# Writing out the first ten and last seven steps of a pipelined two-layer graph kernel, engine by engine

## The chip, the cores and the metric

The kernel runs on one core of a Trainium2 chip. The metric is the device time of one execution in microseconds (us). TensorE (PE), VectorE (DVE), ScalarE (ACT), GpSimd (POOL) and SyncE (SP, which issues the DMAs here) each work through their own instructions in order, and wait for one another through semaphores.

## The reference, cut to what matters

There are 32 graphs of 256 nodes with 256 features, with one adjacency matrix for all of them. Each graph passes through an attention layer with 8 heads and then an aggregation layer. Both start with a layer norm and a ReLU and add their result to the input.

```
h = relu(layernorm(x))
q, k, v = h @ Wq.T + bq, h @ Wk.T + bk, h @ Wv.T + bv        # 8 heads of 32
scores = q @ k.T / sqrt(32);  scores[adj == 0] = -inf
x = x + (softmax(scores) @ v) @ Wo.T + bo
h = relu(layernorm(x))
x = x + deg * (h @ Wi.T + b) + adj @ (h @ Wj.T)               # deg: row sums of adj
```

## The kernel before

One graph is one unit of work. Its 256 nodes are two tiles of 128 partitions. Most products on TensorE are made in three passes over a high and a low part of each operand, so every operand that feeds one is made twice: ScalarE writes the high part (names with `_hi`), VectorE what is left (names with `_lo`). This holds for the six weight matrices too, which is part of the setup.

A graph goes through these tasks, each a small function with the waits it needs. `statistics_1` (DVE), `rsqrt_1` and `norm_1` (POOL) make the normalised input `XN`. `turn_input` (PE) transposes it, `input_hi` and `input_lo` make `HT`. `project_q`, `project_k` and `project_v` (PE) follow, with `q_hi`, `k_hi` (ACT) and `q_lo`, `k_lo`, `copy_v` (DVE) behind them. `scores` (PE) comes in two halves of four heads. For each head `row_minima` (DVE, line 405) adds the mask and takes the minima, and `exps` (ACT, line 307) takes the exponentials; a pair of heads is transposed by `turn_probs` (PE) and copied by `copy_probs` (ACT, line 316). `weigh` (PE) applies them to V; the denominators are spread and turned beside it, and `normalise` (DVE) divides. `attended_hi` (ACT), `attended_lo` (POOL), `project_out` (PE) and `add_input` (DVE) end the first layer. In the second layer `statistics_2` (DVE), `rsqrt_2` and `norm_2` (POOL, line 264) make `XN2`; `turn_hidden` (PE), `hidden_hi` (ACT) and `hidden_lo` (DVE) make `GT`; `neighbours` and `own` (PE) multiply it by two weight matrices (`MJ`, `MIB`), `aggregate` (PE) applies the adjacency, `add_own` and `add_aggregate` (DVE) add up, and `store` (SP) writes the graph out.

The order on each engine is written by hand in a function `step`: a list of tasks, each with an offset that says for which graph it is done. In step g, PE transposes the input of graph g + 1 and aggregates graph g - 6, so about seven graphs are in flight, and 41 steps (-3 to 37) make the 32 graphs. Steps 11 to 28 are a loop of nine passes with two steps each; the others are the same function, unrolled with the tasks of graphs that don't exist left out. The setup stands in front of the steps or is called out of the middle of one: after `q_hi` of graph 0 ScalarE makes the high parts of four weights in a row, and after `q_lo` of graph 0 VectorE makes their low parts and `deg_bias`. TensorE starts with 24 multiplications of zeros (`WARM_UP`, line 575), for which nothing is loaded. Scores, transposes and products share the eight PSUM banks, and `bank_read` holds a TensorE task back until the bank it writes has been read.

Of the kernel before, what the change touches and what calls it, by code (L numbers as in the profile page):

```python
# [17 lines left out]
def graph_layers(nc, x, qk_weights, other_weights, biases, bias_rows, adjacency, ident, out):  # L18
# [13 lines left out]
    with ExitStack() as ctx:  # L32
# [115 lines left out]
        def pipeline(eng, step):  # L148
            def at_number(g):
                return lambda k: (g + k, (g + k) // 2, (g + k) % 2) if 0 <= g + k < B else None  # L150
# [6 lines left out]
            for g in range(-AHEAD, first):  # L157
                step(at_number(g))
# [20 lines left out]
        def _(sp):  # L179
# [32 lines left out]
            pipeline(sp, step)  # L212
# [5 lines left out]
        def _(pool):  # L218
# [66 lines left out]
            pipeline(pool, step)  # L285
# [3 lines left out]
        def _(act):  # L289

            act.wait_ge(qk_loaded, N_DMA * 2)
            act.activation(wk[:, 0], wk_raw, ACT.Copy).then_inc(hi_ok, 1)
            act.wait_ge(setup_dve, 2)
            act.activation(wq[:, 0], wq_scaled[:], ACT.Copy).then_inc(hi_ok, 1)

            def other_weights_hi():
                act.wait_ge(rest_loaded, N_DMA * 2)
                for w, raw in ((wv, wv_raw), (wo, wo_raw), (wi, wi_raw), (wj, wj_raw)):
                    act.activation(w[:, 0], raw, ACT.Copy).then_inc(hi_ok, 1)
# [24 lines left out]
            def q_hi(n, half, p):  # L324
                act.wait_ge(q_mm, n + 1)
# [5 lines left out]
                if is_first(n):  # L331
                    other_weights_hi()
# [61 lines left out]
            pipeline(act, step)  # L394
# [405 lines left out]
```

## Time and profile before

| | before |
|---|---|
| median of the three timed runs | 595.18 us (593.82 to 595.25) |
| profiled execution, its own time | 593.39 us |
| its span, first to last instruction | 591.5 us |
| PE busy | 562.3 us, 95% |
| ACT busy | 524.9 us, 89% |
| DVE busy | 478.4 us, 81% |
| POOL busy | 339.2 us, 57% |
| mean granted TensorE clock | 0.991 |

The span is what an instruction sees; 1.9 us of the execution's own time lie around it. The clock is given as a share of 2.4 GHz, so 0.50 is 1.2 GHz. Busy shares are means over the whole span, while the change touches its first and last tenths, so the rows below are cut by stage. Names of tiles are without the buffer's number. A product of 128x256 over 12 matmuls is one `project_*`, `neighbours` or `own` task. In the rows, `XN` and `X` stand for the tiles of both layers (`XN2` and `X1` too).

### The profile page before, as it was taken

The numbers are of one execution on the slowest core, as the hardware profiler recorded it, in microseconds if no ns is written. First come the engines' busy times: TensorE is split into PE (matmuls) and PEld (weight loads), VectorE is DVE, ScalarE is ACT, GpSimd is POOL, SyncE is SP. The second block draws the span as 40 slices with busy tenths as digits, with TensorE's granted clock in tenths as the row PEclk, the third lists the DMA queues.
The fourth block names the chain that finished last, engine by engine and source line by source line (L and its number), as shares of the span: only waits on it lengthen the run. The fifth ranks groups of instructions, "written<-read, shape, count | busy, mean of one in ns | idle before, by whom it ended". The sixth has DMA issues, their size and how long they took to land.

```text
span 591.5 us, 22899 instructions
## 1 busy us (share of the span) xinstructions
PE 562.3 (95%) x7984; PEld 493.7 (83%) x7984; DVE 478.4 (81%) x1775; ACT 524.9 (89%) x1479; POOL 339.2 (57%) x357
## 2 busy tenths in 40 slices
PE   7678999999999999999999999999999999999974
PEld 7567888888998888889888888988888899887864
DVE  5777888888898888889888888988888889887752
ACT  2599999999999999999999999999999999999940
POOL 6533656766555676555567756555775655544442
PEclk9899999999999999999999999999999999999997
DMA  6201101111110111111101111110111111001101
GB/s 226 90 2 38 38 12 47 56 56 54 57 56 19 34 53 53 53 53 53 33 20 53 53 53 53 53 37 16 53 53 54 57 55 38 26 14 39 55 19 36
DMA packets 28693, 28.44 MB, mean 48 GB/s; under 512 B 1760, under 2 KB 28512, under 8 KB 28640
## 3 DMA queue, kind: packets, MB, share of 16 engines
q1 hardware_dynamic: 28640, 27.73, 15.1%
q8 instruction: 34, 0.56, 0.4%
q14 instruction: 19, 0.16, 0.1%
HBM read 19.34 MB, written 8.39 MB: 47 GB/s over the span
## 4 chain that ended last, share of the span: by engine, by line
PE 85%; DVE 6%; issue 4%; POOL 2%; ACT 1%; POOLq 0%; DVEq 0%; ACTq 0%
PE banks L591 31%; PE banks L584 14%; PE banks L682 10%; PE banks L661 9%; PE banks L694 9%; PE banks L606 5%; PE banks L738 5%; DVE PR L405 2%; PE banks L575 1%; POOL XN L264 1%; DVE bn L422 1%; POOL rs L256 0%; ACT PT L316 0%; DVE X L512 0%; POOL OT L248 0%
## 5 line engine op out<-in xcount | busy, mean ns | idle before, releaser
L307 ACT ACTIVATE PR<-PR,MN 128x256 f32<-128x256 f32 x512 | 254.4, 505 | 1.2 <-DVE MN L405 1.1
L405 DVE CUSTOM_DVE_ANT_0 PR<-banks,mask 128x256 f32<-128x256 f32 x512 | 183.9, 420 | 16.0 <-PE banks L661 14.9
L316 ACT ACTIVATE PT<-banks 128x1024 f32<-128x1024 f32 x128 | 127.6, 1025 | 1.2 <-PE banks L682 1.0
L254 POOL TENSOR_SCALAR ve<-mv 128x2 f32<-128x2 f32 x32 | 7.3, 229 | 166.5 <-DVE mv L429 166.5
L307 ACT ACTIVATION_READ_ACCUMULATOR PR<-PR,MN 128x1 f32 x512 | 101.2, 198 | 0.0
L682 PE MATMUL banks<-idn,PR 64*128 64x64 f32 x2048 | 81.8, 224 | 2.2 <-issue 2.0
L264 POOL TENSOR_SCALAR XN<-X,mv,rs 128x256 f32<-128x256 f32 x64 | 78.2, 1232 | 8.0 <-POOL rs L256 8.0
L235 POOL TENSOR_SCALAR XN<-X,mv,rs 128x256 f32<-128x256 f32 x64 | 79.8, 1258 | 0.7 <-POOL rs L227 0.7
L682 PEld LDWEIGHTS banks<-idn,PR 64*128 64x128 f32 x2048 | 71.7, 139 | 7.7 <-issue 3.2
L661 PEld LDWEIGHTS banks<-K,Q 32*128 32x128 f32 x1536 | 50.5, 184 | 23.9 <-ACT PT L316 8.7
L661 PE MATMUL banks<-K,Q 32*128 32x256 f32 x1536 | 62.9, 293 | 6.1 <-DVE MN L405 5.0
L694 PE MATMUL banks<-PT,V 128*32 128x256 f32 x1024 | 68.5, 385 | 0.0
L248 POOL TENSOR_TENSOR OT<-OF,OT 128x512 fp32r<-128x512 f32 x32 | 41.6, 1300 | 46.0 <-ACT OT L358 46.0
L584 PE MATMUL banks<-HT,w_k 128*128 128x256 f32 x384 | 51.3, 284 | 6.9 <-DVE HT L411 6.9
L591 PE MATMUL banks<-w_j,GT 128*128 128x256 f32 x384 | 55.5, 295 | 1.5 <-DVE GT L522 1.5
L522 DVE SCALAR_TENSOR_TENSOR GT<-banks,GT 128x256 fp32r<-128x256 f32 x64 | 24.2, 420 | 40.2 <-ACT GT L364 40.2
L591 PE MATMUL banks<-w_i,GT 128*128 128x256 f32 x384 | 55.1, 294 | 0.0
L591 PE MATMUL banks<-w_o,OT 128*128 128x256 f32 x384 | 53.2, 288 | 1.9 <-POOL OT L248 1.9
L584 PEld LDWEIGHTS banks<-HT,w_k 128*128 128x128 f32 x384 | 48.2, 193 | 7.4 <-DVE HT L411 5.5
L591 PEld LDWEIGHTS banks<-w_j,GT 128*128 128x128 f32 x384 | 48.7, 193 | 6.1 <-DVE GT L522 2.1
L591 PEld LDWEIGHTS banks<-w_o,OT 128*128 128x128 f32 x384 | 46.8, 188 | 6.3 <-POOL OT L248 2.3
L422 DVE BATCH_NORM_STATS2 bn<-X 128x6 f32<-128x256 f32 x128 | 47.9, 416 | 4.5 <-DMA X<-in_x 3.4
(65 smaller groups left out, 1031.1 us busy)
## 6 DMA issues: line engine op xcount, KB each, us to landing
X<-in_x SPq DMA_DIRECT2D x32, 256.0 KB, 3.5
XB<-in_x SPq DMA_DIRECT2D x32, 256.0 KB, 2.8
out<-other_raw SPq DMA_DIRECT2D x32, 256.0 KB, 2.9
other_raw<-in_other_weights SPq DMA_DIRECT2D x1, 1024.0 KB, 7.3
qk_raw<-in_qk_weights SPq DMA_DIRECT2D x1, 512.0 KB, 3.7
adj_both<-in_adjacency SPq DMA_DIRECT2D x1, 512.0 KB, 4.4
rows<-in_bias_rows SPq DMA_DIRECT2D x1, 384.0 KB, 8.0
idn<-in_ident SPq DMA_DIRECT2D x1, 64.0 KB, 3.5
```

Source lines behind the costliest of these rows:

```text
L235: last = pool.tensor_scalar(XN[p][:, t], X[p][:, t], mv1[p][:, t, 0:1], rs1[p][:, t:t + 1], ALU.subtract, ALU.mult)
L248: pool.tensor_tensor(OT[p][:, 1], OF[p][:], OT[p][:, 0].bitcast(F32), ALU.subtract).then_inc(ot_ok, 1)
L264: last = pool.tensor_scalar(XN2[p][:, t], X1[p][:, t], mv2[p][:, t, 0:1], rs2[p][:, t:t + 1], ALU.subtract, ALU.mult)
L307: last = act.activation(PR[p][:, h, t], PR[p][:, h, t], ACT.Exp, scale=-1.0, bias=MN[p][:, h, t:t + 1], accum_out=DEN[p][:, h, t:t + 1])
L316: act.activation(PT[p][:, u], T_ps[u].rearrange("p g h n -> p g (h n)"), ACT.Copy).then_inc(pt_ok, 1)
L405: last = dve.tensor_tensor_reduce(out=PR[p][:, h, t], in0=S_ps[h][:, t], in1=mask[:, t], scale=1.0, scalar=3e38, op0=ALU.add, op1=ALU.min, ...
L422: last = dve.bn_stats(bn[p][:, t], src[p][:, t])
L584: last = pe.matmul(dst[c], w[:, u, k, P * c:P * c + P], src[:, v, :, k].rearrange("p g t i -> p g (t i)"), start=(n == 0), stop=(n == FC * ...
L591: last = pe.matmul(dst[:, t], block(u, k, t), w[:, v, k], start=(n == 0), stop=(n == FC * len(PASSES) - 1))
L661: last = pe.matmul(S_ps[HC * c + a][:, t], Q[p][rows_a, u, c, P * t:P * t + P], K[p][rows_a, v, c], start=(i == 0), stop=(i == len(PASSES) ...
L682: last = pe.transpose(T_ps[u][:, g, h % 2, at_col:at_col + P // 2], PR[p][rows_g, h, t, P * k:P * k + P], idn[rows_g, rows_g])
L694: last = pe.matmul(O_ps[HD * a:HD * a + HD, c].rearrange("p (t g i) -> p t g i", t=TT, g=2), V[p][:, k, HD * h:HD * h + HD], PT[p][:, h // ...
```

## The change

Three things change. First, the steps -3 to 6 and 31 to 37 are no longer made by `step`: each engine gets two functions, `opening` and `closing`, which list the tasks one by one in an order of their own; steps 7 to 30 with the loop stay as they are. Second, the setup is cut into single tasks with semaphores of their own, which stand between other tasks. Third, VectorE gets functions `norm_1` and `norm_2`, used for `norm_1` of graphs 0 and 1 and `norm_2` of graph 31; `rsqrt_1` and `rsqrt_2` stay on POOL, and so do the normalisations of all other graphs.

```
-            pipeline(dve, step)
+            def norm_1(n, half, p):
+                dve.wait_ge(rs1_ok, n + 1)
+                for t in range(TT):
+                    last = dve.tensor_scalar(XN[p][:, t], X[p][:, t], mv1[p][:, t, 0:1], rs1[p][:, t:t + 1],
+                                             ALU.subtract, ALU.mult)
+                last.then_inc(xn1_ok, 1)
...
+            def weight_lo(name, w, raw):
+                dve.wait_ge(w_hi[name], 1)
+                dve.tensor_tensor(w[:, 1], raw, w[:, 0].bitcast(F32), ALU.subtract).then_inc(w_lo[name], 1)
...
+            def opening():
+                run(statistics_1, graph(0))
+                scale_query_weight()
+                run(norm_1, graph(0))
...
+                run(row_minima, graph(0), 3)
+                degrees()
+                run(input_lo, graph(2))
+                degree_bias()
+                run(k_lo, graph(1))
+                run(row_minima, graph(0), 4)
...
+            pipeline(dve, opening, step, closing)
```

On TensorE the opening brings `project_q(0)` ahead of `project_k(0)`, `project_k(1)` ahead of `project_v(0)` and `scores(0, 1)` ahead of `project_k(2)`; the end of the closing is this:

```
+            def closing():
...
+                run(weigh, graph(B - 1), 1)
+                run(neighbours, graph(B - 2))
+                run(project_out, graph(B - 1))
+                run(own, graph(B - 2))
+                run(turn_hidden, graph(B - 1))
+                run(aggregate, graph(B - 2))
+                run(neighbours, graph(B - 1))
+                run(own, graph(B - 1))
+                run(aggregate, graph(B - 1))
```

Before, `aggregate` of graph 30 stands ahead of `turn_hidden` of graph 31; the rest of this list is the same.

The first place is VectorE near the start, from the low part of the first `HT` on. Here `bn1` and `mv1` are the statistics of layer one, `w_v` to `w_j` the low parts of the weights, `PR` the scores of a head; the number behind a name is the buffer, which is the graph's number modulo 2. Before:

```order
L411 SCALAR_TENSOR_TENSOR HT_0<-banks,HT_0 128x512
L422 BN_STATS bn1_0<-X_0 128x6 x2
L429 BN_AGGR mv1_0<-bn1_0 128x2 x2
L416 SCALAR_TENSOR_TENSOR K_0<-banks,bias_cols,K_0 128x256 x2
L416 SCALAR_TENSOR_TENSOR Q_0<-banks,bq_s,Q_0 128x256 x2
L465 TENSOR_TENSOR w_v<-other_raw,w_v 128x512
L465 TENSOR_TENSOR w_o<-other_raw,w_o 128x512
L465 TENSOR_TENSOR w_i<-other_raw,w_i 128x512
L465 TENSOR_TENSOR w_j<-other_raw,w_j 128x512
L469 TENSOR_SCALAR deg_bias<-rows,deg 128x256 x2
L411 SCALAR_TENSOR_TENSOR HT_1<-banks,HT_1 128x512
L422 BN_STATS bn1_1<-X_1 128x6 x2
```

The change, from the same instruction on:

```order
L678 SCALAR_TENSOR_TENSOR HT_0<-banks,HT_0 128x512
L689 BN_STATS bn1_1<-X_1 128x6 x2
L696 BN_AGGR mv1_1<-bn1_1 128x2 x2
L734 TENSOR_SCALAR mask<-adj_f 128x512
L689 BN_STATS bn1_0<-X_0 128x6 x2
L696 BN_AGGR mv1_0<-bn1_0 128x2 x2
L750 TENSOR_SCALAR XN_1<-X_1,mv1_1,rs1_1 128x256 x2
L683 SCALAR_TENSOR_TENSOR Q_0<-banks,bq_s,Q_0 128x256 x2
L683 SCALAR_TENSOR_TENSOR K_0<-banks,bias_cols,K_0 128x256 x2
L678 SCALAR_TENSOR_TENSOR HT_1<-banks,HT_1 128x512
L722 TENSOR_TENSOR w_v<-other_raw,w_v 128x512
L672 ISA PR_0,MN_0<-banks,mask 128x256
```

The statistics of graph 1 and the mask, which stood ahead of the first `HT`, now stand behind it; the four other weights and `deg_bias` no longer stand between `Q_0` and `HT_1`, only `w_v` follows there, and the first minima (`PR_0`) come two instructions behind `HT_1`.

The second place is ScalarE near the start, again from the first `HT` on. Before:

```order
L322 ACTIVATE HT_0<-banks 128x512
L339 ACTIVATE K_0<-banks,bias_cols 128x256 x2
L329 ACTIVATE Q_0<-banks,bq_s 128x256 x2
L299 ACTIVATE w_v<-other_raw 128x512
L299 ACTIVATE w_o<-other_raw 128x512
L299 ACTIVATE w_i<-other_raw 128x512
L299 ACTIVATE w_j<-other_raw 128x512
L322 ACTIVATE HT_1<-banks 128x512
L339 ACTIVATE K_1<-banks,bias_cols 128x256 x2
L307 ACTIVATE PR_0,DEN_0<-PR_0,MN_0 128x256 x2
```

The change:

```order
L417 ACTIVATE HT_0<-banks 128x512
L390 ACTIVATE w_v<-other_raw 128x512
L426 ACTIVATE Q_0<-banks,bq_s 128x256 x2
L390 ACTIVATE w_o<-other_raw 128x512
L434 ACTIVATE K_0<-banks,bias_cols 128x256 x2
L417 ACTIVATE HT_1<-banks 128x512
L390 ACTIVATE w_j<-other_raw 128x512
L402 ACTIVATE PR_0,DEN_0<-PR_0,MN_0 128x256 x4
L434 ACTIVATE K_1<-banks,bias_cols 128x256 x2
```

The weights stand between the tasks of graph 0, `w_i` comes much later, and the high part of K of graph 1 has moved behind the exponentials of the first two heads.

The third place is the end of VectorE's program: graph 31 has buffer 1, graph 30 buffer 0, and `other_raw` holds `MIB` and `OUT` by then. Before:

```order
L522 SCALAR_TENSOR_TENSOR GT_0<-banks,GT_0 128x4x64 x2
L504 TENSOR_TENSOR OF_1<-banks,RS 128x512
L528 TENSOR_TENSOR MJ_0<-banks,MJ_0 128x512
L512 TENSOR_TENSOR X1_1<-banks,XB_1 128x512
L422 BN_STATS bn2_1<-X1_1 128x6 x2
L429 BN_AGGR mv2_1<-bn2_1 128x2 x2
L534 SCALAR_TENSOR_TENSOR other_raw<-banks,deg,X1B_0 128x256 x2
L543 TENSOR_TENSOR other_raw<-banks,other_raw 128x512
L522 SCALAR_TENSOR_TENSOR GT_1<-banks,GT_1 128x4x64 x2
```

The change:

```order
L813 SCALAR_TENSOR_TENSOR GT_0<-banks,GT_0 128x4x64 x2
L803 TENSOR_TENSOR X1_1<-banks,XB_1 128x512
L689 BN_STATS bn2_1<-X1_1 128x6 x2
L696 BN_AGGR mv2_1<-bn2_1 128x2 x2
L760 TENSOR_SCALAR XN2_1<-X1_1,mv2_1,rs2_1 128x256 x2
L819 TENSOR_TENSOR MJ_0<-banks,MJ_0 128x512
L813 SCALAR_TENSOR_TENSOR GT_1<-banks,GT_1 128x4x64 x2
L827 SCALAR_TENSOR_TENSOR other_raw<-banks,deg,X1B_0 128x256 x2
```

The last normalisation (`XN2_1`) is new here, and the low part of `MJ` and the sums of graph 30 have moved behind it and behind `GT_1`.

## Rows read from the trace of the kernel before

**Rows 1.** Windows of core 0: us from the start, then busy time of each engine, clock.

```profile
25.86:60.19 34.33, 27.97 (x437) 23.45 (x436) 26.59 (x111) 33.30 (x98) 11.63 (x14) 1.00 0.08 25
69.88:86.90 17.02, 17.02 (x250) 14.97 (x249) 14.65 (x56) 16.14 (x46) 10.55 (x11) 1.00 0.12 34
532.00:568.50 36.50, 34.12 (x509) 28.33 (x508) 25.77 (x93) 33.49 (x88) 17.76 (x18) 1.00 0.14 45
```

**Rows 2.** Chain of waits, the first 25 us: start, us, engine, tile and line.

```profile
9.43 0.74 issue
...
11.30 0.70 DVE HT L411
...
12.14 3.08 PE banks L584 x24
...
16.11 0.87 DVE Q L416 x2
...
20.21 0.70 DVE HT L411
```

**Rows 3.** Timeline of all engines to 61 us; in brackets the idle time before.

```profile
4.28 0.75 SPq L195 DMA_DIRECT2D rows<-in_bias_rows  x1
...
6.17 3.90 POOL L235 TENSOR_SCALAR XN<-X,mv,rs 128x256 f32<-128x256 f32 x2 [0.21 <-POOL rs L227]
...
7.27 0.74 DVE L422 BATCH_NORM_STATS2 bn<-X 128x6 f32<-128x256 f32 x2
8.16 0.25 DVE L429 BATCH_NORM_AGGREGATE mv<-bn 128x2 f32<-128x6 f32 x2
...
9.09 0.58 DVE L458 TENSOR_SCALAR mask<-adj_f 128x512 f32<-128x512 f32 x1
...
12.92 0.75 DVE L422 BATCH_NORM_STATS2 bn<-X 128x6 f32<-128x256 f32 x2 [0.93 <-DMA X<-in_x]
...
20.96 2.93 PE L584 MATMUL banks<-HT,w_k 128*128 128x256 f32 x12 [5.37 <-DVE HT L411]
...
23.93 0.84 ACT L339 ACTIVATE K<-banks,bias_cols 128x256 fp32r<-128x256 f32 x2 [5.29 <-PE banks L584]
...
25.04 0.42 DVE L405 CUSTOM_DVE_ANT_0 PR<-banks,mask 128x256 f32<-128x256 f32 x1 [3.08 <-PE banks L661]
...
25.86 0.51 ACT L307 ACTIVATE PR<-PR,MN 128x256 f32<-128x256 f32 x1 [1.09 <-DVE MN L405]
...
60.19 1.03 ACT L316 ACTIVATE PT<-banks 128x1024 f32<-128x1024 f32 x1
```

**Rows 4.** Chain of waits, the last 60 us, columns as in the second group.

```profile
532.00 3.03 PE banks L591 x24
535.03 0.94 PE banks L738 x8
...
575.48 0.73 POOL rs L256
...
580.97 5.49 PE banks L591 x24
586.46 0.92 PE banks L738 x5
```

**Rows 5.** Timeline of PE, 574 to 580 us.

```profile
579.02 0.47 PE L606 MATMUL banks<-idn,XN 64*128 64x64 f32 x8 [3.62 <-POOL XN L264]
```

**Rows 6.** Windows of core 0, two stretches of 1 us, columns as in the first group.

```profile
20.00:21.00 1.00, 0.04 (x1) 0.04 (x1) 0.97 (x3) 0.00 (x0) 0.00 (x0) 0.76 0.95 329
580.00:581.00 1.00, 0.03 (x1) 0.04 (x1) 0.76 (x2) 0.12 (x1) 0.11 (x1) 0.65 0.00 0
```

**Rows 7.** Groups of instructions: line, tiles, shapes, count, busy us, mean ns.

```profile
L469 DVE TENSOR_SCALAR deg_bias<-rows,deg 128x256 f32<-128x256 f32 x2 | 0.6, 340 | 0.0
L264 POOL TENSOR_SCALAR XN<-X,mv,rs 128x256 f32<-128x256 f32 x64 | 78.2, 1232 | 8.0 <-POOL rs L256 8.0
```

**Rows 8.** DMA issues: count, KB each, median us from issue to landing.

```profile
rows<-in_bias_rows SPq DMA_DIRECT2D x1, 384.0 KB, 8.0
```

More of the change, by code:

```diff
@@ L146, in stand_alone, with graph, pipeline @@
             eng.sem_inc(passed, 1)
[L148 removed]
+        def graph(n):
+            return n, n // 2, n % 2
+        def pipeline(eng, opening, step, closing):
             def at_number(g):
[L150 removed]
+                return lambda k: graph(g + k) if 0 <= g + k < B else None
             def at_register(i, base):
@@ L156, in pipeline @@
             pairs = (B - AHEAD - first) // 2
-            for g in range(-AHEAD, first):
+            opening()
+            for g in range(OPENING - AHEAD, first):
                 step(at_number(g))
@@ L161, in pipeline @@
                 step(at_register(i, first + 1))
-            for g in range(first + 2 * pairs, B + BEHIND):
+            for g in range(first + 2 * pairs, B + BEHIND - CLOSING):
                 step(at_number(g))
+            closing()
         def run(task, graph, *args):
@@ L288, in _, with weight_hi @@
+            pipeline(pool, opening, step, closing)
         @block.scalar
         def _(act):
[L291 to L299, printed above, removed]
+            def weight_hi(name, w, raw, loaded):
+                act.wait_ge(loaded, 2 * N_DMA)
+                act.activation(w[:, 0], raw, ACT.Copy).then_inc(w_hi[name], 1)
@@ L397, in _ @@
+            pipeline(act, opening, step, closing)
         @block.vector
@@ L430, in statistics, with statistics_1 @@
                 last.then_inc(ok, 1)
-            def statistics_1(n, half, p, early=False):
-                if is_early(n) and not early:
-                    return
+            def statistics_1(n, half, p):
                 dve.wait_ge(x_loaded[p], N_DMA * (half + 1))
@@ L473, in input_lo, with norm_2 @@
+            def norm_2(n, half, p):
+                dve.wait_ge(rs2_ok, n + 1)
+                dve.wait_ge(xn2_ok, n)
+                wait(dve, gt_mm, n - 1)
+                for t in range(TT):
+                    last = dve.tensor_scalar(XN2[p][:, t], X1[p][:, t], mv2[p][:, t, 0:1], rs2[p][:, t:t + 1],
+                                             ALU.subtract, ALU.mult)
+                last.then_inc(xn2_ok, 1)
             def input_lo(n, half, p):
@@ L765 @@
+            pipeline(pe, opening, step, closing)
 def kernel(x, adj, L0_gnn_Wq, L0_gnn_bq, L0_gnn_Wk, L0_gnn_bk, L0_gnn_Wv, L0_gnn_bv, L0_gnn_Wo, L0_gnn_bo,
```

658 lines of the change are left out of this document (616 added, 42 removed).

## The prediction

> **What bounds the kernel now.** I read the windows by stage first, then the chain of waits at both ends, then the timeline around each long wait. In the middle TensorE is the bound: one step takes 17.02 us and TensorE is busy in all of it, ScalarE in 16.14 [rows 1]. 32 such steps are 545 us, so some 47 us of the span of 591.5 are opening and end, and the change touches only these; steps 7 to 30 stay.
>
> In the opening the bound is first latency, then ScalarE. TensorE's zeros end at 9.43 and it waits 0.74 us for the first normalised input, which GpSimd took 3.90 us for [rows 2, 3]. Both projections of graph 0 are done at 12.14 + 3.08 = 15.22. Then comes the large hole: VectorE makes `q_lo` until 16.98, and after it three low parts of weights it has no use for yet, so `input_lo` of graph 1 starts at 20.21. TensorE is idle for 5.37 us before `project_k(1)` at 20.96, and that product takes 2.93 us because the clock has fallen to 1.2 GHz meanwhile [rows 2, 3, 6]. The first minima start at 25.04, the first exponentials at 25.86. From there to the first `copy_probs` of graph 2 at 60.19, ScalarE is busy in 33.30 of 34.33 us, TensorE in only 27.97 [rows 1, 3]. So when the exponentials start decides when TensorE becomes the bound, behind 60 us.
>
> At the end TensorE is busy in 34.12 of the 36.50 us to 568.5, by which time graph 31 is nearly weighed [rows 1]. What follows is one chain. The last `rs2` is done at 575.48 + 0.73 = 576.21, GpSimd normalises, and TensorE starts `turn_hidden(31)` at 579.02 after 3.62 us of nothing. The clock falls again behind it, and the last two products and the aggregation run from 580.97 to 587.38 at 1.2 GHz [rows 4 to 6].
>
> **The change, part by part.** *First input.* A VectorE pass over 128x256 with a scalar per partition takes 0.34 us, the pair 0.60 (that of `deg_bias`, the nearest row) [rows 7]. VectorE's `norm_1(0)` would end near 6.7. TensorE then waits for its zeros alone, and starts at 9.45: 0.74 earlier. Everything up to `input_lo(0)`, which ended at 11.30 + 0.70 = 12.00, ends at 11.26.
>
> *VectorE to the first minima.* Behind it stand, in the new order, `statistics_1(1)` (7.27 to 8.41: 1.14), the mask (0.58), `statistics_1(2)` (1.14), `norm_1(1)` (0.60), `q_lo` and `k_lo` (0.87 each), `input_lo(1)` (0.70) and the low part of `w_v` (0.70 taken, by `input_lo` of the same size) [rows 2, 3, 7]. 11.26 + 6.60 = 17.86. `scores(0, 0)` starts after `k_lo`, at 16.46, and takes about 1 us, so it is done. From the first minima to the first exponentials it is 0.82 [rows 3]: they start at 18.7 instead of 25.86. Three things must be there in time. The X of graph 2 must be loaded at 12.98; before, asked for only after 10.07, it landed at 12.92, and now it is asked for at 6.7, so I count no wait. `input_hi(1)` needs `norm_1(1)` (14.72), eight transposes and one pass, and is done near 16, before 16.46. ScalarE's `w_v` waits for the load of the other weights and rows: 4.28 + 8.0 = 12.3 [rows 3, 8], while `project_q(0)`, which `q_hi` behind it waits for, ends near 12.9. That load was hidden before; now each microsecond that it comes after 12.4 delays `q_hi`, and X of graph 2 now competes with it.
>
> *ScalarE to `copy_probs(2, 0)`.* The same tasks stand there, and `k_hi(1)` as well (at most 0.84 [rows 3]), which was done earlier before; `w_i` comes behind. 18.7 + 33.30 + 0.84 = 52.84 if ScalarE never waits, against 60.19: 7.35 less. I take 7.0, with 0.35 left for waits. The best case is 8: the allowances above come out shorter. The worst comes from what VectorE now does between minima: two statistics (1.14 each), `degrees` (about 0.6, as the mask) and `deg_bias` (0.60). I cost them at nothing because a head of exponentials keeps ScalarE about 1 us and the minima of one keep VectorE about 0.7, so that VectorE gains 0.3 per head over some sixteen heads. Without that cover they cost 3.5 together, and 3.5 of the gain would be left. TensorE has 34.33 - 27.97 = 6.36 us to spare in the stretch and receives one product more, some 1.5; it does not become the bound. From there on both kernels do the same products, so the opening hands 7.0 us on to step 7. Graph 1's low parts and the halved clock at 21 us are inside this sum.
>
> *Steps 31 to 37.* Up to the last `weigh` TensorE does the same work in a slightly different order. It idled 36.50 - 34.12 = 2.4 us there [rows 1], and the new order keeps the waits that I can name: `scores(31, 0)` still stands directly behind `neighbours(28)`, and `project_out(30)` still follows `neighbours(29)` and needs GpSimd. I count 0, with 1.5 us either way.
>
> *The last normalisation.* From the end of `rs2` to `turn_hidden(31)` it was 579.02 - 576.21 = 2.81 us [rows 4, 5]. On VectorE it is 0.05 to start, 0.60, and 0.05 to TensorE: 0.70. The gain is 2.1; with two passes at 0.42, as the minima's [rows 3], it would be 1.9. Nobody is kept waiting by it: `neighbours_lo(30)` behind it is 0.7 us, and `hidden_lo(31)` needs ScalarE first.
> GpSimd's pass over the same shape takes 1.232 us, 3.6 times VectorE's 0.340 [rows 7]. The Trainium skill speaks against this edit: GPSIMD Engine Reference, section Engine selection, has GpSimd roughly at line rate for one input, so the move would save nothing and the sum would be 9.4. The trace disagrees, by these 1.232 and 0.340 us.
>
> *The clock at the end.* `aggregate(30)` now comes behind `turn_hidden(31)` and waits for `neighbours_lo(30)`, so it runs shortly before `neighbours(31)`. TensorE's longest silence shrinks: it went quiet at 579.02 - 3.62 = 575.40, will do so one aggregation (0.94) earlier, at 574.46, and starts `turn_hidden(31)` at 576.21 + 0.70 = 576.91, which is 2.45 us instead of 3.62 [rows 4, 5]. If the clock stays up, the last three tasks take 3.03 + 0.94 = 3.97 us, as at 532, instead of 587.38 - 580.97 = 6.41 [rows 4]: 2.4 less.
>
> **Sum.** 7.0 + 2.1 + 2.4 = 11.5. Against the profiled execution's own 593.39 that is 581.9. The median of the three runs, 595.18, stands 1.8 above that execution; from it the result would be 583.7. I forecast the middle, **582.8**, with a range of its own of 580 to 585. All times below are on this footing.
>
> **Rivals.** *The clock falls at the end all the same.* It fell between 20 and 21 us, in a silence of 5.37 us, and between 580 and 581, after 3.62 us of nothing, eight transposes and another wait [rows 3, 5, 6]. The new stretch has an aggregation in its middle and shorter silences; no row shows a silence of 2.45 us, so either can be. Then 2.4 are lost: 585.2. [...]
>
> *Waits in the opening take the place of the hole.* Either VectorE's inserted work starves ScalarE (3.5), or GpSimd is late: its new list puts `norm_1(5)` (2.46 by its two passes [rows 7]) and a sum ahead of `attended_lo(1)`, which `project_out(1)` waits for. By my times that is covered by about 1 us. For it speak the in-order queues and a late load; against it that TensorE has 6 us to spare. 3.5 lost: 586.3.
>
> *Slower.* The loop could settle in another phase. Each engine enters step 7 with another lead, and if one wait of 0.48 us in each of the 24 unchanged steps came of it, 11.5 us would be gone; above that the kernel is slower, at 0.6 us it is 597. The place would be `weigh(n, 1)`, which waits for the last `copy_probs`. Against it: ScalarE needs only 16.14 of each 17.02 us [rows 1] and makes up a late start by 0.9 per step.
>
> **Chances.** Forecast 0.56; clock falls 0.20; waits in the opening 0.15; the skill's GpSimd rate, at 584.9, 0.03; slower 0.04; nothing much, because a wait I have not seen eats all, 0.02. Half a microsecond of each is uncertain, and the order of the end adds 1.5 either way, so a range of **579.5 to 588** leaves out less than 2 in 10. No change means within 0.3%, about 1.8 us, what a measurement of this kernel can tell: faster 0.93, same 0.03, slower 0.04.
>
> **What would show it.** Right: first exponentials near 18.7; no window before 60 us with a clock below 1.00; `copy_probs(2, 0)` near 53; steps of 17.02 in the loop; `XN2` on VectorE in about 0.6 and the last `neighbours` and `own` in about 3.0. Wrong: VectorE waiting for a load at 13 us, ScalarE idle by over 1 us between 19 and 53, an opening that ends less than 5 us earlier, or the clock at 0.50 in the last ten microseconds. The forecast fails most if the first exponentials come late, because every microsecond there is one at the end.

## The result, and the profile after

| | before | after |
|---|---|---|
| median, us | 595.21 (593.82 to 595.31, 4 runs) | 588.11 (586.85 to 589.32, 4 runs) |
| profiled execution, us | 593.39 | 588.36 |
| its span, us | 591.5 | 586.6 |

The ratio is 0.9886, 95% interval 0.986 to 0.9911: faster by 7.1 us on the medians, by 5.0 between the two profiled executions. The forecast was 582.8 and its range ended at 588.0. The change is faster, and by about half of what was forecast. The interval leaves no doubt of the sign; of the 2.1 us between the two readings, 1.8 are that the profiled execution before was faster than the median of its kernel.

The profiles of this kernel can be laid beside each other by one ScalarE instruction that stands once in each graph, `copy_denominators(n)` (tile `RS`). Its start, before and after: graph 0 at 44.67 and 40.14, graph 25 at 472.22 and 466.54, graph 31 at 567.57 and 563.17; the spans end at 591.5 and 586.6. So in these two profiles the opening gained 4.5 (at graph 0) to 5.7 (at graph 25) where 7.0 were forecast, the loop kept it (5.58 at graph 1, 5.68 at graph 25), graphs 25 to 31 gave back 1.28, and the end brought 0.50 where 4.5 were forecast.

Opening, timeline of the changed kernel (columns as in [rows 3]):

```profile
12.94 0.75 DVE L689 BATCH_NORM_STATS2 bn<-X 128x6 f32<-128x256 f32 x2 [0.85 <-DMA X<-in_x]
14.01 0.70 DVE L750 TENSOR_SCALAR XN<-X,mv,rs 128x256 f32<-128x256 f32 x2
...
10.88 1.60 PE L1065 MATMUL banks<-HT,w_q 128*128 128x256 f32 x12 [1.51 <-DVE HT L678]
14.86 0.47 PE L1087 MATMUL banks<-idn,XN 64*128 64x64 f32 x8 [1.02 <-DVE XN L750]
17.03 1.65 PE L1142 MATMUL banks<-K,Q 32*128 32x256 f32 x24 [1.70 <-DVE HT L678]
18.61 2.93 PE L1065 MATMUL banks<-HT,w_k 128*128 128x256 f32 x12
21.34 2.31 PE L1072 MATMUL banks<-w_v,HT 128*128 128x256 f32 x12
...
19.69 0.51 ACT L402 ACTIVATE PR<-PR,MN 128x256 f32<-128x256 f32 x1 [3.21 <-DVE MN L672]
...
54.63 1.07 ACT L411 ACTIVATE PT<-banks 128x1024 f32<-128x1024 f32 x1
```

The hole of 5.37 us ahead of `project_k(1)` [rows 3] is gone, and two small ones stand in its place, 1.02 and 1.70. The clock fell in the second. Windows of the changed kernel (columns as in [rows 1], the clock is the third number from the right):

```profile
12.00:16.00 4.00, 2.31 (x25) 2.00 (x23) 3.00 (x11) 3.24 (x8) 2.34 (x5) 1.00 0.06 11
16.00:17.00 1.00, 0.00 (x0) 0.00 (x1) 1.00 (x3) 0.48 (x1) 1.00 (x2) 0.57 0.70 230
17.00:20.00 3.00, 2.97 (x30) 2.78 (x31) 1.60 (x8) 0.31 (x1) 1.50 (x1) 0.50 0.08 15
...
22.00:23.00 1.00, 1.00 (x6) 1.00 (x6) 1.00 (x7) 0.49 (x2) 0.63 (x2) 0.52 0.00 0
...
573.00:579.00 6.00, 4.02 (x24) 3.93 (x25) 4.67 (x8) 0.60 (x1) 1.69 (x2) 0.50 0.00 0
```

From 16.1 to 22.9 us TensorE runs at 1.2 GHz: `project_k(1)` takes 2.93 and `project_v(0)` 2.31. ScalarE gets its exponentials at 19.69, not 18.7. The last row shows the same clock again at the end. There the timeline of the changed kernel answers to [rows 4] and [rows 5]:

```profile
571.47 0.72 POOL L296 TENSOR_TENSOR rs<-ve,minus_half 128x2 f32<-128x2 f32 x1
572.16 2.53 POOL L314 TENSOR_TENSOR X1B<-X,deg_bias 128x512 f32<-128x512 f32 x2
...
572.23 2.61 DVE L760 TENSOR_SCALAR XN<-X,mv,rs 128x256 f32<-128x256 f32 x2 [1.27 <-POOL rs L296]
...
574.98 0.69 PE L1087 MATMUL banks<-idn,XN 64*128 64x64 f32 x8 [4.52 <-DVE XN L760]
575.61 2.07 PE L1219 MATMUL banks<-MJ,adjT_r 128*128 128x256 f32 x8
577.48 2.42 PE L1072 MATMUL banks<-w_j,GT 128*128 128x256 f32 x12
```

`norm_2(31)` on VectorE takes 2.61 us, no less than GpSimd's pair took: from the end of `rs2` to `turn_hidden(31)` it is 2.79 us, and was 2.81. In the groups of instructions (busy us, then mean ns of one) the same operation reads:

```profile
L760 DVE TENSOR_SCALAR XN<-X,mv,rs 128x256 f32<-128x256 f32 x2 | 2.6, 1343 | 1.3 <-POOL rs L296 1.3
L750 DVE TENSOR_SCALAR XN<-X,mv,rs 128x256 f32<-128x256 f32 x4 | 1.4, 402 | 0.2 <-POOL rs L265 0.2
```

402 ns at the start of the program, 1343 at its end, where GpSimd runs two sums from the same moment on, each as long as ever. The pair ends at 574.84, 0.15 us behind the second sum, and its first pass ends as far behind the first sum.

### The profile page after: what moved, and what is told of

Read it like the earlier page. It is cut to its first block, busy times and chain, and to the rows that moved or that the text cites. A ratio compares the mean times of both kernels' runs of the same rounds, so it can differ in the third digit from the quotient of the medians.

```text
span 586.6 us, 22899 instructions
## 1 busy us (share of the span) xinstructions
PE 563.1 (96%) x7984; PEld 493.9 (84%) x7984; DVE 481.5 (82%) x1781; ACT 524.6 (89%) x1479; POOL 331.3 (56%) x351
## 4 chain that ended last, share of the span: by engine, by line
PE 83%; DVE 5%; ACT 4%; issue 3%; DVEq 0%; POOL 0%; ACTq 0%; POOLq 0%
PE banks L1072 31%; PE banks L1065 13%; PE banks L1163 10%; PE banks L1175 9%; PE banks L1142 9%; PE banks L1219 5%; PE banks L1087 5%; DVE PR L672 2%; ACT PT L411 2%; ACT PR L402 1%; DVE bn L689 1%; DVE MN L672 0%; DVE XN L760 0%; DVE GT L813 0%; ACT GT L459 0%
## 5 line engine op out<-in xcount | busy, mean ns | idle before, releaser
L304 POOL TENSOR_SCALAR XN<-X,mv,rs 128x256 f32<-128x256 f32 x62 | 75.8, 1232 | 7.8 <-POOL rs L296 7.8
L275 POOL TENSOR_SCALAR XN<-X,mv,rs 128x256 f32<-128x256 f32 x60 | 74.0, 1244 | 0.9 <-POOL rs L265 0.9
L1072 PE MATMUL banks<-w_i,GT 128*128 128x256 f32 x384 | 53.6, 289 | 0.0
L1065 PE MATMUL banks<-HT,w_q 128*128 128x256 f32 x384 | 50.4, 281 | 2.4 <-DVE HT L678 1.5
L1072 PE MATMUL banks<-w_v,HT 128*128 128x256 f32 x384 | 51.5, 283 | 0.1
```

What stands on the lines that cost most here:

```text
L275: last = pool.tensor_scalar(XN[p][:, t], X[p][:, t], mv1[p][:, t, 0:1], rs1[p][:, t:t + 1], ALU.subtract, ALU.mult)
L304: last = pool.tensor_scalar(XN2[p][:, t], X1[p][:, t], mv2[p][:, t, 0:1], rs2[p][:, t:t + 1], ALU.subtract, ALU.mult)
L1065: last = pe.matmul(dst[c], w[:, u, k, P * c:P * c + P], src[:, v, :, k].rearrange("p g t i -> p g (t i)"), start=(n == 0), stop=(n == FC * ...
L1072: last = pe.matmul(dst[:, t], block(u, k, t), w[:, v, k], start=(n == 0), stop=(n == FC * len(PASSES) - 1))
```

## Experiments

The edits are to the changed kernel unless it says otherwise. The columns 0, 25 and 31 are the starts of `copy_denominators` of that graph. "25 to end" is from the start of `copy_denominators(25)` to the end of the span as printed to 0.1 us, "25 to 31" to that of graph 31; the opening is before both. The spans of the profiles differ by the opening as well, so what a change does to the end is read from "25 to end".

| | 0 | 25 | 31 | 25 to 31 | span | 25 to end |
|---|---|---|---|---|---|---|
| before | 44.67 | 472.22 | 567.57 | 95.35 | 591.5 | 119.3 |
| after | 40.14 | 466.54 | 563.17 | 96.63 | 586.6 | 120.1 |
| `e1_pool_clear` | 38.74 | 465.35 | 562.54 | 97.19 | 583.8 | 118.5 |
| `e3_warm_open` | 37.78 | 464.30 | 560.97 | 96.67 | 585.0 | 120.7 |
| `e4_opening_only` | 38.98 | 465.56 | 560.81 | 95.25 | 584.5 | 118.9 |
| `e5_closing_only` | 46.53 | 473.97 | 571.18 | 97.21 | 593.7 | 119.7 |
| `e6_opening_norm` | 40.40 | 466.92 | 562.30 | 95.38 | 583.5 | 116.6 |
| `e7_all_warm` | 39.17 | 465.64 | 560.84 | 95.20 | 580.8 | 115.2 |
| `e8_act_loop_order` | 37.64 | 464.10 | 564.67 | 100.57 | 587.9 | 123.8 |
| `e9_pe_loop_order` | 38.97 | 465.58 | 566.21 | 100.63 | 592.7 | 127.1 |
| `e10_pairs` | 38.75 | 465.27 | 565.00 | 99.73 | 586.7 | 121.4 |
| `e11_agg_first` | 40.53 | 467.01 | 566.54 | 99.53 | 588.3 | 121.3 |
| `e12_before_warm` | 45.16 | 472.49 | 567.87 | 95.38 | 589.2 | 116.7 |

### GpSimd off the last normalisation

```diff
                 run(norm_2, graph(B - 2))
+                run(add_deg_bias, graph(B - 2))
                 run(attended_lo, graph(B - 1))
                 run(rsqrt_2, graph(B - 1))
-                run(add_deg_bias, graph(B - 2))
+                pool.wait_ge(xn2_ok, B)
                 run(add_deg_bias, graph(B - 1))
```

> The changed kernel, with GpSimd kept off while VectorE normalises graph 31: add_deg_bias(30) stands before attended_lo(31), and add_deg_bias(31) waits until norm_2(31) is done. Theory 1: VectorE's pair took 2.61 us because two add_deg_bias of 1.27 us each ran on GpSimd in the same stretch. Then the pair takes 0.70 to 0.80 us, rs2 to turn_hidden(31) falls from 2.78 to about 0.95, TensorE's last silence from 4.52 to about 2.7, and the span from 586.6 to about 584.7; up to 2 us less still (582.7) if the clock then stays at 1.00, which it did not in the kernel before after a silence of 3.62. Rival: the pair is slow on VectorE by itself at this place (its sources were written just before, or the engine had waited 1.27 us): it stays at 2.3 to 2.6 us and the span within 0.4 of 586.6.

585.86 us (583.99 to 587.87), ratio 0.987 [0.9834, 0.9905]. Timeline of this kernel at the end:

```profile
571.56 0.73 DVE L761 TENSOR_SCALAR XN<-X,mv,rs 128x256 f32<-128x256 f32 x2 [1.27 <-POOL rs L296]
...
572.44 0.46 PE L1088 MATMUL banks<-idn,XN 64*128 64x64 f32 x8 [2.65 <-DVE XN L761]
```

The pair takes 0.73, the silence 2.65 instead of 4.52, and 25 to end falls by 1.6. Theory 1 holds and the rival falls: the place and the sources are the same, only GpSimd's two sums have moved. The clock fell once more (0.52 from 573 to 576), so a shorter silence did not keep it. Of VectorE's other operations not all suffer. In `e6_opening_norm` below, one of these sums runs from 571.85 to 573.12; `add_own(30)`, which reads PSUM as well, runs half beside it, and `add_aggregate(30)` wholly:

```profile
571.63 0.87 DVE L833 SCALAR_TENSOR_TENSOR other_raw<-banks,deg,X1B 128x256 f32<-128x256 f32 x2
571.85 1.27 POOL L320 TENSOR_TENSOR X1B<-X,deg_bias 128x512 f32<-128x512 f32 x1 [0.91 <-issue]
572.53 0.69 DVE L842 TENSOR_TENSOR other_raw<-banks,other_raw 128x512 f32<-128x512 f32 x1
```

They take 0.87 and 0.69, as in the changed kernel, where GpSimd was off by then.

### The clock in the opening

```diff
                 run(project_k, graph(0))
+                fill(3)
                 run(turn_input, graph(1))
+                fill(5)
                 run(scores, graph(0), 0)
...
```

`fill(m)` issues m matmuls of the warm-up's form, zeros into bank 7.

> The changed kernel, with matmuls of zeros into a bank that nobody reads put into TensorE's two gaps of the opening: 3 after project_k(0) and 5 ahead of scores(0, 0). No other instruction moves. Theory 1: the clock fell to 0.50 at 16.4 us because TensorE had stood idle for 1.02 and 1.70 us, and the half clock from 17 to 23 us made k(1) 2.93 and v(0) 2.31 instead of about 1.5 each, which held turn_input(2) and ScalarE (idle for 1.60 us at 22.4). Then the granted clock stays at 1.00 from 10 us on, scores(0, 0) takes about 1.0 instead of 1.65, the first exps start near 19.1 instead of 19.69, copy_probs(2, 0) near 53 instead of 54.63, and the span is 1.5 to 2.5 us shorter (584 to 585). Rival 1: VectorE, 29.54 of 33.81 us busy in that stretch, and ScalarE set the pace, and the half clock is hidden behind them: the clock is 1.00 but copy_probs(2, 0) stays within 0.5 of 54.63. Rival 2: the matmuls of zeros end later than what they wait for and delay turn_input(1) or scores(0, 0): scores(0, 0) starts later than 17.03.

586.98 us (586.33 to 588.97), ratio 0.9895 [0.9866, 0.9924]. Timeline of this kernel:

```profile
14.69 0.46 PE L1091 MATMUL banks<-idn,XN 64*128 64x64 f32 x8 [0.24 <-DVE XN L750]
...
16.85 0.98 PE L1146 MATMUL banks<-K,Q 32*128 32x256 f32 x24 [0.39 <-DVE HT L678]
17.76 1.67 PE L1069 MATMUL banks<-HT,w_k 128*128 128x256 f32 x12
```

One window of it over these products and the next:

```profile
12.00:24.00 12.00, 11.16 (x132) 10.14 (x134) 10.24 (x38) 8.79 (x23) 7.02 (x10) 1.00 0.25 68
```

The clock stays at 1.00, `scores(0, 0)` takes 0.98, the first exponentials start at 18.84, and graph 0's denominators come 2.36 earlier than in the changed kernel's profile, from a first projection at nearly the same time (10.81 and 10.88). So the half clock was not hidden; both rivals fall. That run's end was slower (its `neighbours(31)` and `own(31)` took 2.76 and 2.20 at half clock), which is why the span shows only 1.6.

How often the clock falls there is seen in seven more executions of the same opening, those of the other experiments. From the start of the first projection to `copy_denominators(0)` it is 29.26 in the changed kernel's profile and 29.48 in `e11_agg_first`, with the clock below 0.90 in seven and eight windows of 1 us; 27.59, 27.54, 27.47 and 27.80 in `e1`, `e9`, `e10` and `e6`, with four such windows each; 27.08 and 27.17 in `e4` and `e8`, with none; 26.97 and 27.05 in the two kernels with zeros. The gaps don't tell which it will be: `e4` and `e8` have 1.00 and 1.12 us ahead of `turn_input(1)` and 1.70 ahead of `scores(0, 0)`, like the changed kernel, and `e9` and `e10` next to none and then 2.08 and 1.93. In `e6` the clock fell earlier, within a wait of 3.55 us ahead of the first projection. In `e8_act_loop_order`, where the clock stayed, the timeline is this:

```profile
14.55 0.46 PE L1088 MATMUL banks<-idn,XN 64*128 64x64 f32 x8 [1.12 <-DVE XN L751]
16.72 0.98 PE L1143 MATMUL banks<-K,Q 32*128 32x256 f32 x24 [1.70 <-DVE HT L679]
17.63 1.64 PE L1066 MATMUL banks<-HT,w_k 128*128 128x256 f32 x12
...
18.71 0.51 ACT L403 ACTIVATE PR<-PR,MN 128x256 f32<-128x256 f32 x1 [2.54 <-DVE MN L673]
...
52.14 1.07 ACT L412 ACTIVATE PT<-banks 128x1024 f32<-128x1024 f32 x1
```

First exponentials at 18.71 and `copy_probs(2, 0)` at 52.14: the opening that was forecast, in one execution of the eight, and the one whose first projection started earliest. The first projection itself starts anywhere from 10.47 to 12.60, as the loads land.

### Opening alone, closing alone

```diff
-            for g in range(first + 2 * pairs, B + BEHIND - CLOSING):
+            for g in range(first + 2 * pairs, B + BEHIND):
                 step(at_number(g))
-            closing()
```

> The changed kernel with the opening alone: the last seven steps run by the same lists as all the others, as before the change, and norm_2(31) is GpSimd's again. The trace of the changed kernel reads: opening -5.6, loop 0, closing order +1.5, last normalisation 0, end of the program -0.8. Theory 1 (the closing order loses time by itself): the span is that of the kernel before less 5.6, about 585.9, so a little below the changed kernel (586.6), and the offset stays at -5.6 from step 6 to the end. Theory 2 (the closing order is neutral, and the 1.5 is a lag that another cause, such as the phase in which the loop is left, would bring too): the offset shrinks by 1 to 1.5 between 475 and 541 us in this kernel as well, and the span is about 587.4.

586.18 us (585.55 to 587.51), ratio 0.9875 [0.9849, 0.9901]: as fast as the whole change. Against the kernel before (594.22 beside it) that is 8.0 us on the medians, 5.3 to 9.0 by the interval. For the other half, the five `closing()` lists and VectorE's `norm_2` were put into the kernel before, on each engine like this:

```diff
-            pipeline(pe, step)
+            def closing():
...
+            pipeline(pe, step, closing)
```

> The kernel before with the closing alone: its opening is unchanged, the last seven steps are the written lists, and norm_2(31) is VectorE's. Theory 1 (the closing order loses 1.5 by its own waits, and the end gives 0.8 back): span 591.5 + 0.7 = 592.2, the same waits of TensorE as in the changed kernel (0.99 ahead of scores(31, 0), 1.53 ahead of neighbours(30)), a normalisation pair of about 2.6 us beside GpSimd. Theory 2 (the loss belongs to the meeting of the new opening with the new closing): the span is 590.7 or less and these waits are gone.

595.92 us (594.26 to 596.91, 10 runs), ratio 1.0027 [1.001, 1.0043]: not faster, if anything slower. Its profile is 0.4 us longer than the one before from graph 25 on; it stood 1.9 us behind at graph 0 already, where the instructions are those of the kernel before and the clock fell during the first two projections (2.55 and 2.24 us). Theory 1 holds in both for the end, while the spans missed by 1.4 and 1.5 us, mostly through the opening. With the loop's order the lead stays where it was (6.66 at graph 25, 6.76 at 31); graphs 25 to 31 take 1.3 to 1.9 us longer than before in each of the four kernels with the written lists of TensorE, ScalarE and VectorE as they are (the changed kernel, `e1`, `e3`, `e5`), whichever opening stands ahead. The pair took 2.61 us in the second kernel too, beside GpSimd.

Where the closing order loses is seen from `copy_denominators(25)` to the last silence, in a window of each kernel (columns as in [rows 1]) and in two groups of TensorE's instructions. First the opening alone, the window:

```profile
465.56:568.64 103.08, 99.64 (x1414) 86.53 (x1408) 79.91 (x295) 92.32 (x260) 53.00 (x54) 1.00 0.12 36
```

Its groups (count, busy us, mean ns of one, idle time ahead):

```profile
L1162 PE MATMUL banks<-idn,PR 64*128 64x64 f32 x368 | 14.7, 225 | 0.2 <-issue 0.2
L1218 PE MATMUL banks<-MJ,adjT_r 128*128 128x256 f32 x56 | 7.8, 280 | 0.0
```

The changed kernel, the window:

```profile
466.54:570.45 103.91, 100.08 (x1407) 86.18 (x1400) 77.85 (x290) 92.81 (x260) 51.58 (x52) 1.00 0.12 35
```

Its groups:

```profile
L1163 PE MATMUL banks<-idn,PR 64*128 64x64 f32 x368 | 15.8, 227 | 0.3 <-DVE MN L672 0.3
L1072 PE MATMUL banks<-w_j,GT 128*128 128x256 f32 x84 | 11.8, 290 | 1.5 <-DVE GT L813 1.5
L1219 PE MATMUL banks<-MJ,adjT_r 128*128 128x256 f32 x48 | 7.0, 288 | 0.0
```

The stretch is 0.83 us longer although it holds one aggregation less (0.8 us, which now comes after the silence). TensorE is idle for 3.83 us instead of 3.44: a new wait of 1.5, as `hidden_lo(30)` stands behind `normalise(31)` on VectorE and `neighbours(30)` waits for it, is made up by shorter waits for GpSimd (0.4 instead of 1.9). The rest is in the busy time, 100.08 us instead of 99.64 with one aggregation less. By the groups the same 368 transposes of probabilities take 1.1 us more; but rows of groups that follow each other overlap, so a group's time is not yet a price (see `e10_pairs`).

### Which list loses

Three attempts. In the first two one engine alone goes back to the loop's order, ScalarE in the one and TensorE (`pe`) in the other:

```diff
...
-            pipeline(act, opening, step, closing)
+            pipeline(act, opening, step, None)
```

> The changed kernel with ScalarE's last seven steps by the loop's order, the other engines by their lists. Between copy_denominators(25) and (31) the profiles read: before 95.35, opening alone 95.25, the four kernels with the written closing 96.63 to 97.2. Theory A (ScalarE's order makes the loss: exps stand ahead of spread_reciprocals and copy_probs, which TensorE waits for): 95.3 to 95.6. Theory B (TensorE's order makes it: turn_probs pairs taken apart, and scores(31, 0) and neighbours(30) where VectorE is not ready): 96.5 or more.

> The changed kernel with TensorE's last seven steps by the loop's order, the other engines by their lists. From copy_denominators(25) to (31): Theory A (ScalarE's order makes the loss): 96.5 or more. Theory B (TensorE's order makes it): 95.3 to 95.6. If both stay at 96.5 or more, or both rise above 97.2, the lists can only be judged together.

589.7 and 594.44 us, one run each; 25 to 31 is 100.57 and 100.63. Both theories missed: either mixture is 3.4 to 4.0 us worse than the lists as they are, so an engine's list can only be judged together with the others, and neither run says which of them loses. The third puts the turnings of two pairs of heads back side by side, on top of `e1_pool_clear`, in four places like this one:

```diff
-                run(turn_probs, graph(B - 5), 2)
                 run(aggregate, graph(B - 7))
+                run(turn_probs, graph(B - 5), 2)
                 run(turn_probs, graph(B - 5), 3)
```

> The changed kernel with GpSimd kept off the last normalisation, and in TensorE's closing list turn_probs(n, 2) moved down to stand directly ahead of turn_probs(n, 3) for graphs 27, 29, 30 and 31, as in the loop. From copy_denominators(25) to TensorE's last silence the turning of probabilities took 15.8 us with the written lists and 14.7 with the loop's order, for 368 records each; the rows give 0.64 to 0.71 us for 16 records alone and 1.14 to 1.21 for 32 together. Theory (part of the closing order's loss is these pairs taken apart): 15.0 or less, and that stretch falls from 104.44 to about 103.6; from copy_denominators(25) to the end 117.6 instead of 118.45. Rival (the busy time is only booked differently, the loss sits in the waits for VectorE ahead of scores(31, 0), 1.0 us, and neighbours(30), 1.5 us): the turning falls, the stretch does not, or the later turn_probs(n, 2) makes copy_probs late and the stretch longer.

588.26 us (587.05 to 590.18), ratio 0.9903 [0.9875, 0.9931]. The group of the turning falls from 15.8 to 15.0 us. TensorE as a whole, from graph 25's denominators to its last silence, first in `e1_pool_clear`, then here:

```profile
465.35:569.79 104.44, 100.39 (x1406) 86.28 (x1400) 77.90 (x290) 93.14 (x260) 52.83 (x53) 1.00 0.12 35
...
465.27:572.49 107.22, 100.30 (x1406) 86.14 (x1400) 77.88 (x290) 92.57 (x260) 52.65 (x53) 1.00 0.11 34
```

It is busy for 0.09 us less, not for 0.8, and the stretch is 2.8 us longer. So the rival came true in both halves: most of the 0.8 is a matter of which group a moment is counted in, and `copy_probs` comes late, so that TensorE waits for it. Its waits from 466 to 580 us (what for, us in total, times, longest):

```profile
PE banks L1088 <- ACT PT L412: 1.2, 1, 1.2
...
PE banks L1164 <- ACT PT L412: 1.1, 3, 0.5
```

25 to end is 121.4 instead of 118.5. That taking the pairs apart makes the loss is not shown, and putting them back by itself costs 2.9.

### Filling the last silence

On top of `e10_pairs`, `aggregate(30)` before `turn_hidden(31)`:

```diff
-                run(turn_hidden, graph(B - 1))
                 run(aggregate, graph(B - 2))
+                run(turn_hidden, graph(B - 1))
```

and on VectorE `neighbours_lo(30)` ahead of `add_input(31)`.

> As the run before it, and aggregate(30) moved ahead of turn_hidden(31) on TensorE, with neighbours_lo(30) ahead of add_input(31) on VectorE, so that TensorE's last silence holds 1.1 us of its own work. Theory: aggregate(30) took 1.98 us between turn_hidden(31) and neighbours(31) at half clock; neighbours(31) then waits only for hidden_lo(31), some 1.5 after turn_hidden(31) instead of 2.3, the silence falls from 2.65 to about 1.6, and from copy_denominators(25) to the end it is 0.8 to 1.5 less than in the run before it; the clock still falls, somewhat later. Rival: neighbours_lo(30) delays add_input(31) because MJ comes late from ScalarE, and turn_hidden(31) starts later by as much: no gain.

589.2 us (587.24 to 590.09), ratio 0.9905 [0.9879, 0.9931]; 25 to end 121.3, as without it. Timeline:

```profile
576.71 0.47 PE L1088 MATMUL banks<-idn,XN 64*128 64x64 f32 x8 [1.71 <-DVE XN L761]
578.66 2.10 PE L1073 MATMUL banks<-w_j,GT 128*128 128x256 f32 x12 [1.48 <-DVE GT L814]
580.55 2.73 PE L1073 MATMUL banks<-w_i,GT 128*128 128x256 f32 x12
```

The silence is 1.71 as expected, but `neighbours(31)` starts 1.95 after `turn_hidden(31)`, as it did in `e10_pairs` (1.94), since it waits for VectorE's low part anyway. The clock stays up through both gaps and falls within `neighbours(31)` (0.86 from 579 to 580, 0.50 behind). No gain, though not for the rival's reason: `turn_hidden(31)` starts 10.17 us behind graph 31's denominators here and 10.15 there.

The loop's order at the end, with the normalisation on VectorE, where `aggregate(30)` stands ahead of `turn_hidden(31)` by itself:

```diff
...
                 run(statistics_2, at(-5))
+                if at(-5) is not None and is_last(at(-5)[0]):
+                    run(norm_2, at(-5))
...
                 pool.wait_ge(x1_ok, n + 1)
+                if is_last(n):
+                    pool.wait_ge(xn2_ok, B)
```

> The opening written out, the last seven steps by the loop's order, norm_2(31) on VectorE, and GpSimd's add_deg_bias(31) held back until it is done. From copy_denominators(25) to the end of the span the profiles read: before 119.3, changed kernel 120.1, opening alone 118.9, changed kernel with GpSimd kept off 118.5. Theory 1 (the closing order costs 1.3 to 1.9, VectorE's normalisation is worth 2.0 where GpSimd is off): 118.9 - 2.0 = 116.9, TensorE's silence ahead of turn_hidden(31) 1.6 to 1.8 instead of 3.62, the offset of copy_denominators constant from graph 25 to 31. Rival (the written order is needed for the early normalisation to show, since own(30) and aggregate(30) stand elsewhere in it): 118.4 or more.

585.86 us (584.5 to 586.83), ratio 0.9864 [0.9829, 0.9899]. 25 to end is 116.6 (expected 116.9), 2.4 below the same kernel with GpSimd's normalisation and 1.9 below `e1_pool_clear`, which differs from it by the closing order alone. That 1.9 lies ahead of the last `rs2`: from graph 25's denominators to its end it is 106.2 us in `e1_pool_clear` and 104.0 here. The span of 583.5 comes with a bad opening: the clock fell already at 12 us in that execution.

To it, zeros in all of TensorE's gaps:

```diff
...
+                if is_last(n):
+                    fill(6)
                 pe.wait_ge(xn2_ok, n + 1)
...
                 turn_halves(GT_ps, XN2[p], gt_mm)
+                if is_last(n):
+                    fill(4)
```

> As the run before it (opening written out, loop's order at the end, norm_2(31) on VectorE without GpSimd), with matmuls of zeros that nobody reads in TensorE's gaps: 3 and 5 in the opening, 6 ahead of turn_hidden(31) and 4 behind it. Theory (the clock falls because TensorE stands idle, and what it costs is 1 to 2.3 us in the opening and 1.5 to 2 at the end): granted clock 1.00 from 6 us to the end of TensorE's work, copy_denominators(0) at 37.8 or earlier, neighbours(31) 1.65 and own(31) 1.60 us, 115.4 from copy_denominators(25) to the end, span 580 to 581. Rival: the clock at the end falls for another reason than the gap (it fell in every profile so far, after silences of 2.65 to 4.52 us): neighbours(31) stays at 2.4 to 2.9 us and the span at 582 or more.

582.46 us (581.19 to 584.81, 6 runs), ratio 0.981 [0.978, 0.9839], 11.6 us below the kernel before (594.04 beside it). Timeline at the end:

```profile
570.39 0.46 PE L1099 MATMUL banks<-idn,XN 64*128 64x64 f32 x8 [0.38 <-DVE XN L766]
570.78 1.16 PE L1069 MATMUL banks<-zeros 128*128 128x128 f32 x8
572.47 1.68 PE L1084 MATMUL banks<-w_j,GT 128*128 128x256 f32 x12 [0.53 <-DVE GT L819]
573.99 1.58 PE L1084 MATMUL banks<-w_i,GT 128*128 128x256 f32 x12
```

The window over it:

```profile
560.00:577.00 17.00, 14.67 (x136) 12.82 (x134) 8.27 (x19) 3.51 (x6) 4.73 (x5) 1.00 0.05 17
```

`neighbours(31)` and `own(31)` are at full clock, and 25 to end is 115.2 (expected 115.4). What was expected of `copy_denominators(0)` missed, 39.17 instead of 37.8, because the first projection started at 12.12, with the loads.

Last, the same zeros in the kernel before, 19 in its hole of 5.37 us and 12 and 5 around `turn_hidden(31)`:

```diff
...
             def project_k(n, half, p):
+                if isinstance(n, int) and n == 1:
+                    fill(19)
...
```

> The kernel before, with matmuls of zeros that nobody reads in TensorE's two long silences: 19 ahead of project_k(1) (5.37 us idle there), 12 ahead of turn_hidden(31) (3.62) and 5 behind it (1.48). Everything else stays. Theory 1 (what the clock costs is separate from what the order brings): clock 1.00 at 20 to 24 and at the end, project_k(1) 1.65 instead of 2.93, neighbours(31) and own(31) 1.65 instead of 3.03 and 2.5: span 591.5 - 1.3 - 1.7 = 588.5, with the spread of the loads' landing of about 1 us either way. Rival (the opening of the kernel before is set by VectorE and by loads, so that a faster project_k(1) is hidden): first exps stay near 25.86 and only the end gains, 589.8.

591.09 us (590.64 to 592.37, 5 runs), ratio 0.9951 [0.9935, 0.9967]. At the end it is worth 2.5 us (116.74 against 119.24 from graph 25 on, to the hundredth), more than the 1.7 expected. In the opening `project_k(1)` takes 1.64, but the first exponentials start at 26.33: loads were later, and in that execution the clock was down during the first two projections already (2.22 and 2.57). The profile of `e5_closing_only` has the same opening without zeros and the clock down in the same place (2.55 and 2.24), so the two can be laid beside each other. First `e5`, from the first projection to the first exponentials, then `e12`:

```profile
12.29 2.55 PE L844 MATMUL banks<-HT,w_k 128*128 128x256 f32 x12 [2.54 <-DVE HT L560]
27.72 0.51 ACT L348 ACTIVATE PR<-PR,MN 128x256 f32<-128x256 f32 x1 [1.53 <-DVE MN L554]
...
12.68 2.22 PE L591 MATMUL banks<-HT,w_k 128*128 128x256 f32 x12 [2.46 <-DVE HT L414]
26.33 0.51 ACT L310 ACTIVATE PR<-PR,MN 128x256 f32<-128x256 f32 x1 [1.05 <-DVE MN L408]
```

It is 15.43 us without zeros and 13.65 with them. So the half clock of `project_k(1)`, and of `scores(0, 0)` behind it, was worth 1.8 us in the old opening, in one pair of executions, and the rival, that it is hidden, falls there.

## Why the prediction was wrong

**The opening, 7.0.** The mechanism was right. The part that failed in the profiled execution is "no window before 60 us with a clock below 1.00", and with it `scores(0, 0)` "at 16.46, and takes about 1 us": it started at 17.03, since it also waits for `input_lo(1)`, a wait in its `bank_read` that the working passed over, and took 1.65. The zeros priced what the clock did in that execution at 2.3 us. Where it stayed up, the row came out as forecast, 18.71 in `e8`, and that is partly luck: the first `HT` was done at 10.32 there instead of 11.26, and two waits that the working counted as none took the lead back, 0.94 us for the X of graph 2 and 0.72 ahead of the first minima, behind `scores(0, 0)`. The load is one of the prediction's own signs of being wrong. In the changed kernel it held VectorE for 0.85 us: asked for at 6.77 instead of 10.10, it let VectorE go on at 12.94, and before at 12.92. VectorE's inserted work was indeed covered: in `e8` ScalarE was busy for 33.34 of the 33.43 us behind its first exponentials.

The size of 7.0 is not refuted. At the forecast's own mark, `copy_probs(2, 0)`, the profile gained 5.6 of 60.19, the eight executions of this opening 5.2 to 8.1, and the opening alone 8.0 on the medians. What failed for certain is the end: 4.5 were forecast, and from graph 25 on the changed kernel's profile is 0.8 us longer.

**The last normalisation, 2.1.** The gain was nothing. "Nobody is kept waiting by it" looked at who waits for VectorE and not at who runs beside it. The new list of GpSimd puts two sums at just that moment, and the pair took 2.61 instead of 0.60. With GpSimd off it took 0.73: that brought 1.6 us in the closing order, and in the loop's order the whole step, against GpSimd's normalisation, 2.4. [rows 3] held a warning: GpSimd's first normalisation took 3.90 us, beside VectorE's subtractions and statistics over SBUF, where the mean of such a pair is 2.46 [rows 7]. The working used that 3.90 as a price and did not ask why.

The Trainium skill names a possible cause: SBUF — State Buffer, section SBUF: two separate sides, says that VectorE and GpSimd share a pair of SBUF ports that one of them holds for a whole instruction. The trace agrees as far as it goes: 1343 ns beside GpSimd's sum and 409 without it, each pass ending 0.15 us behind a sum; that ports are the reason no run here shows.

**The clock at the end, 2.4.** The silence did not shrink to 2.45, it grew to 4.52. That TensorE goes quiet 1.75 us ahead of the end of `rs2` was right (1.74); the rest is the pair, 2.79 instead of 0.70. But the step fails by itself too: with 2.65 and 1.71 us of silence (`e1`, `e11`) the clock fell all the same, as it did in each of the eleven profiles without zeros at the end. The rival of this name, given 0.20, came true. Held up by zeros, the clock is worth 1.4 us in `e6` to `e7` and 2.5 in the kernel before: for that kernel the size was right, the means was not.

**Steps 31 to 37, 0 with 1.5 either way.** The closing order costs 1.9 (`e1` against `e6`), just outside, and this term stood at nothing. The working named two waits and missed a third, 1.5 us ahead of `neighbours(30)`, which shorter waits for GpSimd happen to make up. What is left is longer busy time of TensorE, 0.4 us more with an aggregation less; which of its products pays, and why, `e8` to `e10` could not show. Whether another written order would do better stays open too.

**The sum.** From graph 25 on: closing order +1.9, normalisation -2.4, GpSimd beside it +1.6. These steps lead from `e4` to the changed kernel and so add up to their difference, +1.1; from the kernel before the profiles read +0.8. With the opening's -5.7 that is the -4.9 of the spans. The median fell by 2.1 more than the profile. The old opening has a spread too: from the first projection to graph 0's denominators it is 32.53 us in the profile before and 34.24 in `e5`, with the same instructions, so the profile before was a good execution. Loop and sign were right.

## What to carry to other kernels

When a pass is moved to VectorE, look at what GpSimd does in the same two microseconds, not only at who waits for the result: beside its sums over SBUF a pass lost all that it was moved for. Where a forecast needs TensorE's clock to stay up, count on work in the gap and not on a shorter gap: matmuls of zeros into a bank that nobody reads were worth 1.4 to 2.5 us at the end here, where the reordering brought nothing. And an order written by hand for the last steps should be measured without the rest of the change: this one cost 1.9 us that the opening paid for.

## What was not expected of the hardware

- VectorE's 128x256 normalising pass from SBUF to SBUF takes 402 to 410 ns alone and 1343 beside a GpSimd sum of 128x512, which keeps its 1.27 us. Passes that read PSUM were not slowed beside the same sum (0.69 for `add_aggregate`, 0.87 for the pair of `add_own`).
- With the same instructions in the opening, and gaps of 0 to 1.2 and 1.7 to 2.1 us, TensorE's clock stayed at 2.4 GHz in two executions and fell to 1.2 in five, for three to seven microseconds; in an eighth it fell before them, with a gap of 3.55 us ahead. A microsecond or two in such a place can't be read from a single profile.
